# AdaLN, differential attention and quantised FFN on one core: condition products moved, bias products as row sums, up and down transposes at the maxima, last block in chunks

**Profiler page.** How to read it: one execution, slowest core, us unless ns; L and a number is a source line. 1 busy time by engine, 2 the same in 40 slices (tenths; PEclk the granted TensorE clock), 3 DMA queues, 4 the chain that set the end, 5 groups by cost and what they waited for, 6 DMA issues and landing times.

```text
span 225.4 us, 4018 instructions
## 1 busy us (share of the span) xinstructions
PE 214.4 (95%) x1556; PEld 185.9 (82%) x1559; DVE 161.2 (71%) x327; ACT 121.3 (54%) x203; POOL 109.3 (48%) x126
## 2 busy tenths in 40 slices
PE   6799999999999999999999999999999899998991
PEld 5699899889999999999999999999999444452480
DVE  1634435899488569688696876958676879998964
ACT  3447824655044919144181541906329889885870
POOL 8240841244000626229377383784951145683782
PEclk9999999999999999999999999999999999999998
DMA  6980008500000000000000000000000000000045
GB/s 188 330 319 7 0 3 236 174 0 3 0 0 3 0 0 3 0 3 1 1 3 0 0 3 0 0 3 0 3 0 0 1 3 1 0 3 0 0 164 208
DMA packets 6970, 9.37 MB, mean 42 GB/s; under 512 B 788, under 2 KB 4904, under 8 KB 6952
## 3 DMA queue, kind: packets, MB, share of 16 engines
q1 hardware_dynamic: 6480, 8.85, 11.6%
q10 hardware_dynamic: 152, 0.26, 0.3%
q0 software_dynamic: 320, 0.01, 0.1%
HBM read 7.02 MB, written 2.10 MB: 40 GB/s over the span
## 4 chain that ended last, share of the span: by engine, by line
PE 86%; DVE 9%; POOL 1%; issue 1%; ACT 1%; POOLq 0%; DVEq 0%
PE ps L1137 57%; PE ps L1509 8%; PE ps L1351 3%; PE ps L1121 2%; PE ps L1592 2%; PE ps L1403 2%; DVE hmax L935 2%; PE ps L1170 1%; PE ps L1575 1%; DVE downT L786 1%; PE ps L1188 1%; PE ps L1316 1%; DVE hi L996 1%; PE ps L1210 1%; PE ps L1614 1%
## 5 line engine op out<-in xcount | busy, mean ns | idle before, releaser
L505 ACT ACTIVATE prob<-prob 128x512 f32<-128x512 f32 x32 | 19.8, 620 | 35.5 <-DVE prob L809 35.5
L1070 POOL TENSOR_TENSOR ptl<-prob,pth 128x512 fp32r<-128x512 f32 x16 | 20.3, 1295 | 37.9 <-ACT pth L417 37.9
L1137 PE MATMUL ps<-xh,x1h 128*128 128x256 f32 x128 | 37.2, 290 | 0.0
L1137 PE MATMUL ps<-xh,x1l 128*128 128x256 f32 x128 | 36.1, 282 | 0.0
L1137 PE MATMUL ps<-xl,x1h 128*128 128x256 f32 x128 | 36.1, 282 | 0.0
L1137 PE MATMUL ps<-vh,ptl 128*128 128x258 f32 x112 | 31.7, 283 | 0.0
L786 DVE TENSOR_REDUCE downT<-ps 128x256 f32<-128x1024 f32 x16 | 19.5, 1217 | 12.3 <-PE ps L1137 12.2
L1070 POOL TENSOR_TENSOR ptl<-prob,xh 128x512 fp32r<-128x512 f32 x13 | 16.5, 1296 | 17.8 <-ACT xh L417 17.8
L1137 PEld LDWEIGHTS ps<-xh,x1h 128*128 128x128 f32 x128 | 24.4, 190 | 0.2
L1137 PEld LDWEIGHTS ps<-xl,x1h 128*128 128x128 f32 x128 | 24.4, 191 | 0.0
L1137 PEld LDWEIGHTS ps<-xh,x1l 128*128 128x128 f32 x128 | 24.4, 191 | 0.0
(11 more groups left out here) (264 smaller groups left out, 616.2 us busy)
## 6 DMA issues: line engine op xcount, KB each, us to landing
result<-yst SPq DMA_DIRECT2D x8, 256.0 KB, 2.1
xn<-in_x SPq DMA_DIRECT2D x2, 512.0 KB, 9.4
xn<-in_x SPq DMA_DIRECT2D x3, 256.0 KB, 5.6
wdn<-in_L_ffn_w_down SPq DMA_DIRECT2D x1, 704.0 KB, 6.9
wgn<-in_L_ffn_w_gate SPq DMA_DIRECT2D x1, 640.0 KB, 4.5
wun<-in_L_ffn_w_up SPq DMA_DIRECT2D x1, 640.0 KB, 5.2
a<-in_L_ffn_aux_weight SPq DMA_DIRECT2D x2, 256.0 KB, 5.1
wvf<-in_L_cond_Wv SPq DMA_DIRECT2D x1, 512.0 KB, 11.1
```

The costliest lines, as they stand in the source:

```text
L505: act.activation(prob[:, 2 * k:2 * k + 2, :], prob[:, 2 * k:2 * k + 2, :], ACT.Exp, scale=ATT_SCALE).then_inc(p_ready, 1)
L1070: pool.tensor_tensor(ptl[:, g % 2, 2 * k:2 * k + 2, :], prob[:, 2 * k:2 * k + 2, :], pth[g % 2][:, 2 * k:2 * k + 2, :].bitcast(F32), ALU.s ...
L1137: last = pe.matmul(dst, a, b, start=(n == 0), stop=(n == len(passes) - 1))
```

**Old kernel.**

| what | value |
|---|---|
| median of 3 runs | 229.44 us (228.91 to 229.47) |
| profiled execution | 227.23 us, span 225.4 us, granted clock 0.995 |
| PE busy | 214.4 us, 95% of the span |
| DVE busy | 161.2 us, 71% |
| ACT, POOL busy | 121.3 us (54%), 109.3 us (48%) |
| chain that ended last | PE 86%, DVE 9%, POOL, ACT and issue 1% each |

**Task.**

```python
# layer 0: per-sequence mix matrix, three projections, tanh, residual
w = scale * weight * cond[:, None, :];  w = w * rsqrt(sum(w * w, axis=2) + 1e-8)
x = x + tanh(mix(w, x) @ W @ A1 @ A2 + bias)
# layer 1: attention over x, minus alpha times that over the condition
Q1, K1 = cond @ Wq1 + bq1, cond @ Wk1 + bk1
Q2, K2, V = x @ Wq2 + bq2, x @ Wk2 + bk2, concat(cond, x) @ Wv + bv
y = (softmax(Q2 K2^T / 16) - alpha * softmax(Q1 K1^T / 16)) @ V
# FFN of 704 hidden features, activations and weights rounded to 8 bits;
# an activation's scale is a maximum over the whole tensor
yq = fake_quant(y);  h = fake_quant(silu(yq @ Wg^T) * (yq @ Wu^T))
out = x + h @ Wd^T
```

**Patch.**

- SP's list: the weights of Q1 and K1 come third and fourth, A2 behind the second half of x; two DMAs spread the bias rows bq2 and bk2 over all partitions, ahead of Wv, behind a wait for the condition's transpose; the FFN weights also wait for the row sums.
- PE: `cond_vectors` moves ahead of mix(0), around `scaled_T(0)`, takes the condition's columns as first transposed, and writes bank 1; DVE copies the result before mix(0) uses that bank. `warm(WARM2)` goes.
- The normalising factor has four linked steps in place of five; `scaled_T` signals each of its halves.
- The bias vectors are made on DVE: four products of 128x256, weights times spread bias, with a sum along the row. The dot products' partial sums are added on DVE, and one product with ones remains.
- The second `up` transposes go between the last two output tiles; the `down` transposes and their copies go to the second maximum, ahead of the filler products, of which there are fewer.
- Piece (1, 1) of y is widened by DVE, no longer by POOL, and (0, 0) directly behind its rounding. Piece (0, 0) of the hidden values is widened by DVE.
- The last block finishes oc = 0 first, and oc = 1 in two chunks in banks of their own; DVE scales each in place and adds x, and SP stores nine pieces, the last two of 128 KB.

```diff
-    after_attend = {4: ("gate", 0), 5: ("gate", 1), 6: ("up", 0), 7: ("up", 1)}
+    after_attend = {4: ("gate", 0), 5: ("gate", 1), 6: ("up", 0)}
...
-    at_end = [("out", NP - 2), ("tile", 0), ("down", 0), ("tile", 1), ("down", 1)]
+    at_end = [("out", NP - 2), ("tile", 0), ("up", 1), ("tile", 1)]
...
-    pieces = [(0, 0, "dve", "pool"), (0, 1, "act", "act"), (0, 2, "dve", "pool"), (0, 3, "dve", "pool"),
+    pieces = [(0, 0, "dve", "dve"), (0, 1, "act", "act"), (0, 2, "dve", "pool"), (0, 3, "dve", "pool"),
...
+        own_bank = {("out", NP - 2): 2, ("tile", 0): 3, ("tile", 1): MAXB, ("up", 1): 4}
+        down_bank = (5, 4)
+        last_bank = (3, 4)
...
+            sp.dma_start(wq1s[:], square(wq1)).then_inc(ld_q1, 16)
+            sp.dma_start(wk1s[:], square(wk1)).then_inc(ld_k1, 16)
             sp.dma_start(wf[:], square(l0_w)).then_inc(ld_wf, 16)
             sp.dma_start(a1[:], square(l0_a1)).then_inc(ld_a1, 16)
-            sp.dma_start(a2[:], square(l0_a2)).then_inc(ld_a2, 16)
             for c in range(DC):
                 sp.dma_start(xn[:, 0, c, half(1)], x_rows(0, c)[:, half(1)]).then_inc(ld_x0[1][c], 16)
+            sp.dma_start(a2[:], square(l0_a2)).then_inc(ld_a2, 16)
             sp.dma_start(wq2s[:], square(wq2)).then_inc(ld_qk, 16)
             sp.dma_start(wk2s[:], square(wk2)).then_inc(ld_qk, 16)
             for c in range(DC):
                 sp.dma_start(xn[:, 1, c, :], x_rows(1, c)).then_inc(ld_x1[c], 16)
-            sp.dma_start(wq1s[:], square(wq1)).then_inc(ld_q1, 16)
-            sp.dma_start(wk1s[:], square(wk1)).then_inc(ld_q1, 16)
+            sp.wait_ge(yT_raw_ps, 1)
+            for row, v in ((bq2_row, bq2), (bk2_row, bk2)):
+                sp.dma_start(row, v.rearrange("(a d) -> a d", a=1).broadcast_to([P, D])).then_inc(ld_bias_rows, 16)
             sp.dma_start(wvf[:], wv.rearrange("(c p) n -> p c n", p=P)).then_inc(ld_v, 16)
 
             sp.wait_ge(g_ps, 1)
             sp.wait_ge(vec_ps, 1)
+            sp.wait_ge(uw_ready, 2 * DC)
             for w, wn in ((w_gate, wgn), (w_up, wun)):
                 sp.dma_start(wn[:, 0:IF, :], w[0:IF * P, :].rearrange("(c p) n -> p c n", p=P)).then_inc(ld_ffn, 16)
...
             def mixT_hi(b):
-                act.wait_ge(wT_ps, b + 1)
                 act.wait_ge(ycol_ready, 1)
                 for i in range(DC):
+                    act.wait_ge(wT_ps, b * DC + i + 1)
                     act.activation(wTh[:, b, i, :], ps[:, 6 + i, b * D:(b + 1) * D], ACT.Copy,
                                    scale=col("ycol", b * DC + i)).then_inc(wTh_ready, 1)
...
+            for c in range(DC):
+                act.wait_ge(downT_ps, c + 1)
+                copy(downT[:, :, c * P:(c + 1) * P],
+                     ps[:, down_bank[c], :].bitcast(BF16)[:, 0:IC * P].rearrange("p (i n) -> p i n", i=IC), downT_ready)
             act.wait_ge(ih_ready, 1)
...
-            link(dve.tensor_tensor(col("t0", 0, 4), col("t0", 0, 4), col("s2", 0, 4), ALU.mult))
-            link(dve.tensor_scalar(col("t0", 0, 4), col("t0", 0, 4), -0.5 * MIX_SCALE, 1.5 * MIX_SCALE, ALU.mult,
-                                   ALU.add))
-            dve.tensor_tensor(col("dn", 0, 4), col("r0", 0, 4), col("t0", 0, 4), ALU.mult).then_inc(dn_ready, 1)
+            link(dve.tensor_tensor(col("t0", 0, 4), col("r0", 0, 4), col("s2", 0, 4), ALU.mult))
+            link(dve.scalar_tensor_tensor(out=col("t0", 0, 4), in0=col("t0", 0, 4), scalar=-0.5 * MIX_SCALE,
+                                          in1=col("r0", 0, 4), op0=ALU.mult, op1=ALU.mult))
+            dve.scalar_tensor_tensor(out=col("dn", 0, 4), in0=col("t0", 0, 4), scalar=1.5 * MIX_SCALE,
+                                     in1=col("r0", 0, 4), op0=ALU.add, op1=ALU.mult).then_inc(dn_ready, 1)
...
             dve.wait_ge(rowsT_ps, 1)
+            dve.wait_ge(vec_ps, 1)
+            dve.tensor_copy(col("qk0", 0, 8), ps[:, 1, 0:8]).then_inc(vec_copied, 1)
...
-            dve.wait_ge(vec_ps, 1)
-            dve.tensor_copy(col("ucol", 0, 4), ps[:, 7, 0:4]).then_inc(vec_ready, 1)
+            dve.wait_ge(ld_bias_rows, 32)
+            dve.wait_ge(ld_qk, 32)
+            for name, w, row in (("ucol", wk2s, bq2_row), ("wbcol", wq2s, bk2_row)):
+                for c in range(DC):
+                    dve.scalar_tensor_tensor(out=junk_row, in0=w[:, c, :], scalar=1.0, in1=row, op0=ALU.mult,
+                                             op1=ALU.mult, accum_out=col(name, c)).then_inc(uw_ready, 1)
+                    dve.wait_ge(uw_ready, (name == "wbcol") * DC + c + 1)
+            dve.wait_ge(vec_copied, 1)
+            dve.wait_ge(cols_ready, 1)
             for c in range(DC):
-                link(dve.tensor_scalar(col("q1", 2 * c, 2), ps[:, 7, 4 + 2 * c:6 + 2 * c],
-                                       cols[:, C_BQ1 + c:C_BQ1 + c + 1], None, ALU.add))
+                link(dve.tensor_scalar(col("q1", 2 * c, 2), col("qk0", 2 * c, 2), cols[:, C_BQ1 + c:C_BQ1 + c + 1],
+                                       None, ALU.add))
             for c in range(DC):
-                dve.scalar_tensor_tensor(out=col("prod", 2 * c, 2), in0=ps[:, 7, 8 + 2 * c:10 + 2 * c],
-                                         scalar=cols[:, C_BK1 + c:C_BK1 + c + 1], in1=col("q1", 2 * c, 2),
-                                         op0=ALU.add, op1=ALU.mult).then_inc(vec_ready, 1)
-            dve.tensor_tensor(col("bb", 0, 2), cols[:, C_BQ2:C_BQ2 + 2], cols[:, C_BK2:C_BK2 + 2],
+                link(dve.scalar_tensor_tensor(out=col("prod", 2 * c, 2), in0=col("qk0", 4 + 2 * c, 2),
+                                              scalar=cols[:, C_BK1 + c:C_BK1 + c + 1], in1=col("q1", 2 * c, 2),
+                                              op0=ALU.add, op1=ALU.mult))
+            dve.tensor_tensor(col("pz", 0, 2), col("prod", 0, 2), col("prod", 2, 2), ALU.add).then_inc(vec_ready, 1)
+            dve.tensor_tensor(col("pz", 2, 2), cols[:, C_BQ2:C_BQ2 + 2], cols[:, C_BK2:C_BK2 + 2],
                               ALU.mult).then_inc(vec_ready, 1)
...
             dve.wait_ge(misc_used, misc_reads(("tile", 1)))
+            def x_widen(n, c, count):
+                dve.wait_ge(xi_dve, count)
+                dve.tensor_copy(x_piece(xq, n, c), x_piece(xi, n, c)).then_inc(xq_dve, 1)
+
             x_round(0, 0)
+            x_widen(0, 0, 1)
             x_round(1, 0)
-            dve.wait_ge(xi_dve, 1)
-            dve.tensor_copy(x_piece(xq, 0, 0), x_piece(xi, 0, 0)).then_inc(xq_dve, 1)
             x_round(1, 1)
             dve.tensor_scalar(gus[:], wsc[:, 0:12], col("sx"), None, ALU.mult).then_inc(scales_ready, 1)
+            x_widen(1, 1, 3)
...
                         dve.tensor_scalar(piece_of(hi8, hir, q), piece_of(hid, hidr, q), col("ih"), None,
                                           ALU.mult).then_inc(rounded["dve"], 1)
-                for q in pieces:
+                    if q == pieces[0] and n == 0:
+                        widen(q)
+                for q in pieces[1:]:
                     if q[0] == n and q[3] == "dve":
-                        dve.wait_ge(rounded[q[2]], rounded_upto(q, q[2]))
-                        dve.tensor_copy(piece_of(hq, hqr, q), piece_of(hi8, hir, q)).then_inc(hq_ready["dve"], 1)
+                        widen(q)
                 if n == 0:
                     link(dve.tensor_scalar(col("dsc", 0, 2), wsc[:, 12:14], col("hs"), None, ALU.mult))
                 if n >= 1:
                     (down_out if n - 1 < ROWS else scaled)(n - 1)
-            scaled(NH - 1)
+
+            def scaled_last(oc, k):
+                n, s = NH - 1, slice(k * D, (k + 1) * D)
+                dve.wait_ge(rows_ps, (NH - 1 - ROWS) * DC + 1 + k + 1)
+                at_bank = ps[:, last_bank[k], 0:D]
+                dve.scalar_tensor_tensor(out=at_bank, in0=at_bank, scalar=col("hs"), in1=wbc[:, k, :], op0=ALU.mult,
+                                         op1=ALU.mult).then_inc(last_scaled, 1)
+                dve.wait_ge(last_scaled, k + 1)
+                dve.tensor_tensor(yst[:, n, oc, s], at_bank, yst[:, n, oc, s], ALU.add).then_inc(added["dve"], 1)
+
+            scaled(NH - 1, [0])
+            for k in range(2):
+                scaled_last(DC - 1, k)
 
...
-            x_widen(1, 1, xi_dve, 3)
...
+                    elif c == 1:
+                        pe.wait_ge(vec_copied, 1)
...
-            warm(WARM2)
...
                                          diag[:, b, o, :], start=True, stop=True)
-                last.then_inc(wT_ps, 1)
-
+                    last.then_inc(wT_ps, 1)
+
+            def cond_vectors(at_col, w):
+                for m in range(DC):
+                    for k in range(DC):
+                        last = pe.matmul(ps[:, 1, at_col + 2 * m:at_col + 2 * m + 2], w[:, k, m * P:(m + 1) * P],
+                                         col("ycol", 0, 4)[:, k:k + DC + 1:DC], start=(k == 0), stop=(k == DC - 1))
+                return last
+
+            pe.wait_ge(ycol_ready, 1)
```

(68 more changed lines are left out.)

95 lines of the change are left out of this document (34 added, 61 removed), and 2 rows, old and new, of the table at.

**Outcome.** Faster: a run takes 1.1% less time than it did.

| | before | after |
|---|---|---|
| median of 20 runs each | 228.91 us | 229.64 us |
| lowest to highest | 227.26 to 229.47 | 224.52 to 231.04 |
| profiled execution | 227.23 us, span 225.4 | 230.98 us, span 229.2 |

The ratio of the comparison is 0.9886, with an interval of 0.9847 to 0.9925, and is formed from each kernel's runs within 1.5% of its fastest, which leaves out 11 of the 20 runs of after. By it the forecast median would be 229.44 x 0.9886 = 226.8, inside the range and 1.0 above the 225.8 forecast; by the plain median the kernel gained nothing. Over all 20 runs the means are 228.8 before and 228.6 after. These figures differ so much because the 20 runs fall into four groups: 224.5 to 224.6 (4 runs), 227.5 (5), 229.6 to 229.8 (4) and 230.8 to 231.0 (7). Before has two: 227.3 to 227.5 (3) and 228.5 to 229.5 (17). What separates the groups is the question of this study.

What follows compares the result with a forecast made beforehand. TensorE was taken to bound nearly the whole span, apart from start-up, the two maxima and the end. The terms summed to -3.65 us, off the 229.44 median, giving 225.8 us, range 224.8 to 227.2.

Steps and rivals of the forecast that it cites:

- start-up, to mix(0): Start-up: mix(0) starts at 10.9 instead of 11.34, the Q1 product hidden in the wait for the diagonal; -0.45 us.
- to mix(2): bias eights, POOL's wait: Before mix(2): two bias eights leave TensorE, 1.58, but a wait of about 0.95 for POOL's low halves appears; -0.65 us.
- eight within mix(2): Middle of mix(2): one condition eight leaves TensorE and counts in full; -0.8 us.
- end eight, dot products, DVE's wait: After mix(2): an eight goes, dot products shrink 0.3, TensorE waits 0.7 for DVE's bias vectors; -0.4 us.
- first maximum, up transposes: First maximum: the second `up` transposes, 0.43 on TensorE, leave the gap between two products; -0.2 us.
- third pair: First unit's FFN products: the third pair no longer waits for POOL's cast, since DVE casts that piece; -0.35 us.
- second maximum: Second maximum: transposes and copies hidden; DVE's added cast costs 0.45, one POOL cast gone gives -0.3; net +0.15 us.
- end: Last block: halves and chunks finish apart, last issue gains 0.55, smaller last store 0.4; -0.95 us.
- The rival on the other side: Second maximum: fewer fillers let TensorE's clock fall to 1.2 GHz, down(0) and down(1) take 5.2 more; 231.0 us, chance 0.05.
- rival of half speed: DVE's bias-vector row sums: products with sums run at half pace, 0.77 instead of 0.52 each; 226.8 us, chance 0.2.

Runs made afterwards that it cites:

- e2: The changed kernel with the five filler transposes put back ahead of the first x transposes; median 225.9 us, ratio 0.989.
- e9: e5 with the two casts that the change moved from POOL to DVE back on POOL; median 226.72 us, ratio 0.9895.
- e8: e5 with the end as before the change (both halves of the last block together, one 256 KB store); median 227.41 us, ratio 0.9947.
- e3: The changed kernel with both two-column condition products moved from the start-up to just ahead of mix(2), no fillers; median 226.08 us, ratio 0.9904.
- e5: The changed kernel with five fillers back and the condition products just ahead of mix(2) (e3 and e2 together); median 224.89 us, ratio 0.9893.
- e10: e6 with e7's edit on ACT, so late condition products, fillers, early row sums and ACT's order together; median 225.14 us, ratio 0.9837.
- e6: e5 with DVE's four row sums moved from behind its read of mix(2) to ahead of its wait for `gh`; median 223.75 us, ratio 0.9826.
- e7: e2 with e6's row-sum move and ACT's first high half of the second sequence copied one step earlier; median 223.8 us, ratio 0.9809.
- e11: e10 with four more filler transposes behind the transposes of the first x; median 224.61 us, ratio 0.9847.
- e1: The changed kernel measured again, no edit; median 229.79 us, ratio 0.9926.

**Why the prediction was right and wrong.**

By the fastest groups (224.5 against 227.3) the kernel gained 2.8 us where 3.65 were forecast; the forecast's range holds the 226.8 that the measured 0.9886 makes of the median, its point does not. That it does is partly luck: the ratio leaves out the 11 late runs, which the forecast did not see coming, and over all 20 runs the means differ by 0.2. Step by step, in e2's trace against the one of before, both at full pace; each figure is the change of a distance on TensorE, and together they make the difference of the spans, -2.5:

| step | forecast | measured |
|---|---|---|
| start-up, to mix(0) | -0.45 | +0.05 with fillers (e2, in the chain 11.39); -0.15 to -0.3 without, an estimate |
| to mix(2): bias eights, POOL's wait | -0.65 | -0.63; wait 1.13 |
| eight within mix(2) | -0.8 | -0.76 |
| end eight, dot products, DVE's wait | -0.4 | -0.19; wait 0.84 |
| first maximum, up transposes | -0.2 | +0.14 |
| third pair | -0.35 | -0.37, -0.31 kept; -0.50 in e9 |
| second maximum | +0.15 | +0.12; 0.11 in e9 |
| end | -0.95 | -0.92; about -1.0 in e8 |

**The start-up** is the step that failed. It counted the Q1 product, like the fillers that it replaced, as time inside a wait ("so it costs nothing") and asked only when operands come. With the two-column products in the start and the fillers gone, 19 of 32 runs ended above 229.5; in the one of them that was profiled the start ran at the pace of 1.2 GHz until 20.6. The price I had for the clock, 0.215 for each product of 512 columns at the lower level, was right in kind; I looked for it at the second maximum alone, and there e2's trace shows a granted clock of 1.00 from 200 to 212, with five fillers where ten and eight had stood, and the ten products of down(1) in 2.53 (208.26) go at the full pace. The rival on the other side was the right mechanism at the wrong place. e3 and e5 show it without fillers and with them: with the condition products elsewhere the groups above 229.5 are gone in 24 of 24 runs. Why a given run is late at all is not settled. e10 had late starts with none of the suspects in place, and in six profiles the clock was late before the first product that differs from the kernel before. What is shown is that the products in the start go with lateness of 5 us and more; how they do it is open.

Even at full pace the start gives less than forecast. In e2's timeline the way from the scaled transposes to mix(0) takes 2.51 (8.81 to 11.32) against my 2.39, and begins 0.3 after the 8.50 that e5 and e3 show, because the fillers and the Q1 product push it. From 8.50 it would give 11.0, and the 0.2 between the fastest groups of e2 and of the changed kernel, off the 11.39 of the chain, gives 11.2.

**Bias eights and POOL.** Right, with its wait. POOL ended `xl` at 28.03, where 28.06 was read from before and 27.6 forecast: it follows the start of mix(0), as the forecast had it, and mix(0) did not come earlier. POOL starts 12.0 behind mix(0) in before, e2, e5 and e6 alike; the eights that left stand behind what it follows and don't move it. ACT's order does: 10.6 in e7 and e11. With that and the early sums, e7's fastest runs are 2.1 below e2's, whose two waits were 1.13 and 0.84.

**Row sums.** The form took 0.42 and its read 0.08, one after another at 0.46 to 0.47 (32.52, 32.98), against my 0.52. The rival of half speed falls: 0.42 is less than the 480 ns of the form with one PSUM source. The Trainium skill's point in Vector Engine (DVE) Microarchitecture Reference, "Points that are easy to get wrong", on two SBUF sources that are not bf16, is not borne out here for 256 elements. What was undersized was behind the sums: the linked small ones stand 0.26 apart, not 0.2, so the vector came 4.4 us after mix(2) as forecast, by two errors that cancel, and TensorE waited 0.84, not 0.7. The dot products shrank by 0.2, not 0.3.

**First maximum.** The 0.43 of the up transposes did leave TensorE ahead of the last group of products, but that starts only 0.23 earlier by it (167.21 against 168.97, 1.76, when mix(3) had been 1.53 earlier), since it waits for ACT's high half, and the 0.23 was lost again before the first output tile (173.85 against 175.38, 1.53). From there to the second tile DVE's scaling took another 0.14: TensorE waits 0.36 for `on_x` with the transposes already behind it. My -0.2 assumed half of the 0.43 would last; none did. The third pair came as forecast, and e9 gives it 0.50: there the third pair stands 3.09 behind DVE's reciprocal (176.24), in before 2.96 (177.54 to 180.50), since DVE now widens (0,0) before it rounds the two pieces behind it.

**Second maximum.** Right: +0.12 and +0.11. The cover for the down transposes held: the hidden rounding follows the maximum as before (202.20 to 203.44, before 203.97 to 205.14, 0.07 more).

**The end.** Right in mechanism, and in size by two errors that cancel. The chunks took 0.49 and 0.42, DVE was done at 220.22, and SP issued half, chunk and chunk at 219.68, 220.06 and 220.53 (the second of the two merged in the row), 0.38 and 0.47 apart, so SP was the late one, as forecast. But the last issue gained 0.79 (on the scale of before, 1.58 later, 220.53 is 222.11, against 222.90), not 0.55; and from it to the end of the span there are 2.4 us in place of 2.50, so the smaller transfer gave about 0.1, not 0.4.

**What to carry to other kernels.**

A filler in front of a critical stretch can be more than cover: before replacing it, look at what TensorE's clock does there, and at the spread of twenty runs, not at one profile. Gains at full pace add up term by term as the chain says, and two waits that the forecast named (POOL's at mix(2), DVE's before the dot products) were worth 2 us more once the work in front of them was reordered, which is more than any single step of the change. Where reordering moves work into a wait that another edit removes (e10), only one of the two pays.

**What was not expected of the hardware.**

- The same program takes 224.5 or 231.0 us, 2.9% apart; between the two profiles compared above, 6.28 us, it is the first 21 us alone. The Trainium skill, TensorE: Matmul & The Clock Gate, "What's actually happening", has the ramp differ from run to run, which these runs bear out, and puts its penalty under 1% of a typical span; here the measurement decides, and it is 6.3 of 225.
- The granted clock column can read 1.00 while 256-column products follow at 0.21, the pace of 1.2 GHz (the profile of after); in e1 the same pace stands beside 0.50. Even in e2's trace the four transposes of `wl` at 3.83 take 1.11 and the four of `wf` at 10.60 take 0.63, with 1.00 beside both. So a start that has not risen yet looks in that column like one that has; the distance of the starts tells them apart.
- A DVE multiply with two SBUF inputs and a sum took 0.42 us alone and 1.38 to 1.59 beside a POOL operation with two SBUF inputs, and the first chunk of the end, with one PSUM input in each operation, took 0.49 and 0.42 beside POOL's add.
